# Row statistics carried with the scattered rows, an overflow block prepared earlier, and products of values and output weights moved forward

### Which function is being tuned?

```python
# 3rd feed-forward: top 2 of 8 experts, silu(g) * u @ down, weighted
# 4th attention: 16 query heads, 4 key/value heads of 64, 77 keys, rotary
K, V = kv @ Wk, kv @ Wv                 # per head; Q and K are rotated
out = softmax(Q @ K.T * scale + bias) @ V   # heads joined
x = x + out @ Wo
# 4th feed-forward, on layernorm(x)
eid  = argmax(softmax(xf @ router_w + router_b))
rank = position of the token in its expert's queue
valid = rank < 320
y_tok = relu(buf[e] @ w1[e] + b1[e]) @ w2[e] + b2[e]   # for valid tokens
yov   = relu(xf @ ow1 + ob1) @ ow2 + ob2               # for the others
x = x + where(valid, y_tok, yov)
```

### What was edited?

In `moe3`, VectorE writes each token's mean and inverse deviation into two tail columns before the scatter, and the statistics after the loads (a chain of small operations and a square root on ScalarE) go. The first overflow block is normalised and transposed beside the last expert. In `middle`, the products of values and output weights come before the key transposes, one bank at a time in three banks, all evicted by ScalarE (before: pairs, one bank by VectorE, one by ScalarE); 36 warming products follow. In `attn_gqa` the first tile's rotary sum moves from GpSimd to VectorE, 12 warming products follow the first query products, and two of the result loads are issued ahead of the value loads.

```diff
+            nv.tensor_copy(tails[:, :, MEAN], c.mean[:, :])
+            nv.tensor_copy(tails[:, :, RSTD], c.rstd[:, :])
...
-            def stats(e):
...
+            def normal_rows(e):
                 dve.wait_ge(x_in[e % 4], 16 * (e // 4 + 1))
...
+                for j in range(3 - e % 2):
+                    row = block_of(e, j)
+                    last = nv.tensor_scalar(XL[:, j, :], row[:, 0:D], row[:, MEAN:MEAN + 1], row[:, RSTD:RSTD + 1],
                                             ALU.subtract, ALU.mult)
...
-                if e + 2 < E3:
-                    stats(e + 2)
+                else:
+                    dve.wait_ge(s["ox_in"], 16)
+                    over_normal(0)
+                    over_copy(0)
...
-            slot_std(0)
-            slot_std(1)
...
                 if e + 1 < E3:
                     x_transpose(e + 1)
+                else:
+                    over_transpose(0)
                 outputs(e)
...
-            pe.wait_ge(s["y_ok"], NCH)
-            over_transpose(0)
...
                 over_transpose(n + 1)
                 wait(pe, s["oy_ok"], n)
+                if is_static(n):
+                    pe.wait_ge(s["y_ok"], NCH - 1)
```

```diff
+        pe.wait_ge(s["vT_ok"], 2)
+        pe.wait_ge(s["g_in"], 16 * 5)
+        pe.wait_ge(s["slot_ok"], 2)
+        for n in range(8):
+            b, m = n // 4, n % 4
+            for o in range(2):
+                rows = slice(o * DH, (o + 1) * DH)
+                wait(pe, s["vw_ok"], 2 * n + o - 2)
+                nt.matmul(bank_vw[(2 * n + o) % 3][0:SK, :], VT[rows, m, b * SK:(b + 1) * SK],
+                          Wo3[rows, 2 * m:2 * m + 2, :].rearrange("p a n -> p (a n)"), start=True, stop=True).then_inc(s["vw_ps"], 1)
         for b in range(B):
             pe.wait_ge(s["kr_ok"], 2 * B if b else 2)
...
-        pe.wait_ge(s["vwa_ok"], 8)
-        pe.wait_ge(s["vwd_ok"], 8)
+        keep_warm(c, c.ps[5], 36)
+        pe.wait_ge(s["vw_ok"], 16)
+        pe.wait_ge(s["kb_ok"], 2 * B)
```

```diff
+            expert_results(c, sp, j + 2)
             sp.dma_start(VW[:, j, 0:NB - 1, :], c.vw_dram[j, 0:(NB - 1) * P, :].rearrange("(j p) n -> p j n", p=P)
...
-            expert_results(c, sp, j + 2)
...
-            if inside(t + 1):
+            if inside(t + 1) and t + 1 >= 1:
...
+            if i < 1:
+                dve.wait_ge(s["roped"], i + 1)
+                nv.tensor_tensor(qr[:, :], t1[:, :], t2[:, :], ALU.add).then_inc(s["rope_ok"], 1)
...
-        for t in range(-2, NT + 1):
+        step(-2, 2)
+        keep_warm(c, c.ps[0], 12)
+        for t in range(-1, NT + 1):
```

More of the change, by code:

```diff
@@ L1042, in middle @@
     vw_dram = c.vw_dram
-    bank_k, bank_vT, bank_kT = c.ps[0], [c.ps[1], c.ps[2]], [c.ps[3], c.ps[0]]
+    bank_vw = [c.ps[1], c.ps[2], c.ps[3]]
+    bank_k, bank_vT, bank_kT = c.ps[0], [c.ps[1], c.ps[2]], [c.ps[4], c.ps[0]]
     s = sems(c, "m_", "chain", "ve_ok", "std_ok", "norm_in", "router_in", "w_in", "xc_ok", "sc_ok",
@@ L1048, in middle @@
              "rank_ps", "slot_ok", "table_ok", "scat", "wm_ps", "wm_ok", "bT_ps", "bT_ok", "gu_ps", "sig_ok", "sg_ok",
-             "hid_ok", "hT_ps", "hT_ok", "y_ps", "y_ok", "ne_ok", "idx_ok", "g_in", "k_ps", "vT_ps", "vT_ok", "kr_ok", "krT_ps", "vw_ps", "vwa_ok", "vwd_ok",
+             "hid_ok", "hT_ps", "hT_ok", "y_ps", "y_ok", "ne_ok", "idx_ok", "g_in", "k_ps", "vT_ps", "vT_ok", "kr_ok", "krT_ps", "vw_ps", "vw_ok", "kb_ok",
              "vw_out", "pz_ok", "hm_ok")
@@ L1094, in store_values @@
         def store_values(n):
-            sp.wait_ge(s["vwa_ok"], n + 1)
-            sp.wait_ge(s["vwd_ok"], n + 1)
+            sp.wait_ge(s["vw_ok"], 2 * n + 2)
             h = slice(4 * (n % 4), 4 * (n % 4) + 4)
@@ L1455, in _ @@
                 nv.tensor_tensor(KR[:, b, :, o, :], a1[b], a2[b], ALU.add).then_inc(s["kr_ok"], 1)
[L1456 to L1460, removed]
         def hidden(b):
@@ L1644, in _ @@
                           ).then_inc(s["vT_ok"], 1)
+        for n in range(8):
+            h = 4 * (n % 4)
+            for o in range(2):
+                act.wait_ge(s["vw_ps"], 2 * n + o + 1)
+                na.activation(VWs[n // 4][:, h + o:h + o + 3:2, :],
+                              bank_vw[(2 * n + o) % 3][0:SK, :].rearrange("k (a n) -> k a n", a=2), ACT.Copy
+                              ).then_inc(s["vw_ok"], 1)
         act.wait_ge(s["hm_ok"], 1)
@@ L1649, in _ @@
                 na.activation(c.gKB[:, b, :, o, :], bank_kT[b][:, 0:G * SK].rearrange("p (g k) -> p g k", k=SK), ACT.Identity,
[L1650 to L1657, removed]
+                              scale=hmask_scaled[:, o:o + 1]).then_inc(s["kb_ok"], 1)
         bT_copy(0)
@@ L1859, in _ @@
             last.then_inc(s["krT_ps"], 1)
+        pe.wait_ge(s["wm_ok"], 4 * KC)
         pe.wait_ge(s["table_ok"], 1)
[L1861 to L1872, removed]
-        pe.wait_ge(s["vwa_ok"], 8)
-        pe.wait_ge(s["vwd_ok"], 8)
+        keep_warm(c, c.ps[5], 36)
+        pe.wait_ge(s["vw_ok"], 16)
+        pe.wait_ge(s["kb_ok"], 2 * B)
         def transpose(b):
@@ L2241 @@
 C2 = CAP - 2 * P
+MEAN, RSTD = D + 1, D + 2
 TOKEN_ORDER = [2 * q + b for b in range(B) for q in range(NT // B)]
@@ L2266, in moe3 @@
     XL = sb(c, "x_XL", [P, 3, D])
-    sst = sb(c, "x_sst", [P, 3 * 6])
-    smean, sve, sstd, srstd = (sb(c, "x_" + n, [P, 3]) for n in ("smean", "sve", "sstd", "srstd"))
     xT = [sb(c, f"x_xT{b}", [P, KC, CAP]) for b in range(2)]
@@ L2278, in moe3 @@
              "w_in", "ow_in", "w1a_in", "w1b_in", "w2a_in", "w2b_in", "x0_in", "x1_in", "x2_in", "x3_in", "xt0_in", "xt1_in",
-             "ox_in", "sv_ok", "ss_ok", "xl_ok", "xT_ps", "xT_ok", "h_ps", "h_ok", "y_ps", "y_ok", "y_set",
-             "y0_out", "y1_out", "y2_out", "osv_ok", "oss_ok", "oxl_ok", "oT_ps", "oT_ok", "oh_ps", "ohid_ok", "oy_ps",
+             "ox_in", "xl_ok", "xT_ps", "xT_ok", "h_ps", "h_ok", "y_ps", "y_ok", "y_set",
+             "y0_out", "y1_out", "y2_out", "oxl_ok", "oT_ps", "oT_ok", "oh_ps", "ohid_ok", "oy_ps",
              "oy_set", "o_seen", "oy_ok", "o_out")
@@ L2392, in _ @@
             chain = Chain(dve, s["chain"])
-            nv.tensor_copy(c.x[:, :].rearrange("p (i n) -> p i n", n=XW)[:, :, D].bitcast(I32), c.ids[:, :])
+            tails = c.x[:, :].rearrange("p (i n) -> p i n", n=XW)
+            nv.tensor_copy(tails[:, :, D].bitcast(I32), c.ids[:, :])
             dve_rstd(c, dve, chain, s["ve_ok"], s["std_ok"])
+            nv.tensor_copy(tails[:, :, MEAN], c.mean[:, :])
+            nv.tensor_copy(tails[:, :, RSTD], c.rstd[:, :])
             for k, i in enumerate(TOKEN_ORDER):
@@ L2451, in _, with block_of @@
             nv.tensor_scalar(nbi[:, :], nbf[:, 1:2], 2.0, None, ALU.max).then_inc(s["nb_ok"], 1)
+            def block_of(e, j):
+                return X[e % 4][:, j, :] if j < 2 else X3[e // 2 % 2][:, :]
             def rows_of(e, j):
[L2454 to L2468, removed]
-            def stats(e):
+                return block_of(e, j)[:, 0:D]
+            def normal_rows(e):
                 dve.wait_ge(x_in[e % 4], 16 * (e // 4 + 1))
@@ L2473, in stats @@
                     dve.wait_ge(xt_in[e // 2 % 2], 32 * (e // 4 + 1))
[L2474 to L2482, removed]
                 wait(dve, s["xT_ps"], e)
-                chain(nv.reciprocal(srstd[:, 0:nblk], sstd[:, 0:nblk]))
-                for j in range(nblk):
-                    last = nv.tensor_scalar(XL[:, j, :], rows_of(e, j), smean[:, j:j + 1], srstd[:, j:j + 1],
+                for j in range(3 - e % 2):
+                    row = block_of(e, j)
+                    last = nv.tensor_scalar(XL[:, j, :], row[:, 0:D], row[:, MEAN:MEAN + 1], row[:, RSTD:RSTD + 1],
                                             ALU.subtract, ALU.mult)
@@ L2509, in finish, with over_rows, over_normal, over_copy @@
                 nv.tensor_tensor(y[:, :], y[:, :], rows, ALU.add).then_inc(s["y_ok"], 1)
-            stats(0)
+            def over_rows(n):
+                return Xo[:, ds(n * XW, D)]
+            def over_normal(n):
+                wait(dve, s["oT_ps"], n)
+                nv.tensor_scalar(XLo[:, :], over_rows(n), Xo[:, ds(n * XW + MEAN, 1)], Xo[:, ds(n * XW + RSTD, 1)],
+                                 ALU.subtract, ALU.mult).then_inc(s["oxl_ok"], 1)
+            def over_copy(n):
+                dve.wait_ge(s["oT_ps"], n + 1)
+                nv.tensor_copy(xTo[:, :], c.ps[0][:, 0:D]).then_inc(s["oT_ok"], 1)
             normal_rows(0)
-            stats(1)
             x_copy(0)
@@ L2523, in _ @@
                     finish(third(e // 2), [(e - 1, slice(0, C2)), (e, slice(C2, P))], rows_of(e - 1, 2))
[L2524 to L2542, removed]
             def over_finish(n):
@@ L2551, in over_finish @@
                 nv.tensor_tensor(yo[:, :], yo[:, :], over_rows(n), ALU.add).then_inc(s["oy_ok"], 1)
[L2552 to L2557, removed]
             def over_step(n):
```

(11 more changed lines are left out.)

### What did one profiled run look like?

The page is one execution under the profiler, slowest core; times in us unless marked ns, Lnnn a source line. Parts: engine busy times, 40 slices in busy tenths (PEclk is TensorE's granted clock), DMA queues, the critical chain, the costliest instruction groups (busy, mean ns, idle before and its releaser), DMA issues. The chain is left out here.

```text
span 1071.4 us, 17147 instructions
## 1 busy us (share of the span) xinstructions
PE 906.0 (85%) x5755; PEld 646.2 (60%) x5755; DVE 741.2 (69%) x1709; ACT 376.4 (35%) x856; POOL 385.1 (36%) x283
## 2 busy tenths in 40 slices
PE   3899979999899967864799689999998409999987
PEld 2677744444577755632478357777776207777776
DVE  5788857989688869776477689999875622243133
ACT  2466540000255547731355143434333203122212
POOL 1566503333466724246155223333332140111111
PEclk9899989999989997967899999999999759999999
DMA  5000079999200009012365641111110762633200
GB/s 171 1 1 0 1 234 292 314 328 327 101 1 1 0 8 252 1 51 95 98 196 162 217 138 48 48 48 48 48 48 1 246 218 80 196 108 132 87 11 18
DMA packets 87257, 117.14 MB, mean 109 GB/s; under 512 B 12464, under 2 KB 75949, under 8 KB 86781
## 3 DMA queue, kind: packets, MB, share of 16 engines
q1 hardware_dynamic: 77455, 88.15, 27.2%
q10 hardware_dynamic: 4408, 15.46, 4.3%
q0 software_dynamic: 5328, 12.70, 3.3%
HBM read 68.08 MB, written 50.16 MB: 110 GB/s over the span
## 5 line engine op out<-in xcount | busy, mean ns | idle before, releaser
L925 PE MATMUL psum<-m_W,lnT 128*128 128x512 f32 x256 | 114.3, 598 | 0.0
L405 POOL TENSOR_TENSOR prob<-prob,a_rden 128x1232 f32<-128x1232 f32 x32 | 71.9, 2248 | 80.0 <-DVE a_rden L477 80.0
L925 PEld LDWEIGHTS psum<-m_W,lnT 128*128 128x128 f32 x256 | 47.2, 190 | 58.3 <-issue 57.0
L2210 PE MATMUL psum<-g_VW,pT 128*128 128x256 f32 (+1 forms) x320 | 73.4, 384 | 1.6 <-ACT pT L2129 1.6
L2688 PE MATMUL psum<-x_xT,x_w 128*128 128x320 f32 x256 | 72.2, 441 | 1.5 <-DVE x_xT L2495 1.5
L910 POOL TENSOR_TENSOR m_masked<-m_rel,m_mrow 128x1232 f32<-128x1232 f32 x16 | 42.9, 2684 | 77.5 <-DMA masked_bias<-m_masked 60.3
L2366 POOL DMA_INDIRECT out_x<-x_yt,x_X x20 | 19.7, 985 | 140.5 <-DVE x_yt L2509 139.9
L2210 PEld LDWEIGHTS psum<-g_VW,pT 128*128 128x128 f32 (+1 forms) x320 | 59.5, 190 | 12.6 <-ACT pT L2129 5.1
L1968 POOL TENSOR_TENSOR prob<-prob,g_rden 128x1232 f32<-128x1232 f32 x16 | 36.0, 2248 | 83.9 <-DVE g_rden L2066 83.9
L2688 PEld LDWEIGHTS psum<-x_xT,x_w 128*128 128x128 f32 x256 | 49.2, 194 | 22.9 <-issue 4.2
L1965 POOL TENSOR_TENSOR g_qr<-g_t 128x1024 f32<-128x1024 f32 x16 | 37.7, 2357 | 70.5 <-DVE g_t L2036 70.5
(11 more groups left out here) (445 smaller groups left out, 2076.7 us busy)
## 6 DMA issues: line engine op xcount, KB each, us to landing
routed_rows<-hole SPq DMA_DIRECT2D x8, 2210.0 KB, 33.9
masked_bias<-m_masked ACTq DMA_DIRECT2D x16, 616.0 KB, 7.8
g_bias<-masked_bias SPq DMA_DIRECT2D x16, 616.0 KB, 3.8
x_w<-in_L_ffn_w SPq DMA_DIRECT2D x16, 512.0 KB, 4.7
x_w<-in_L_ffn_w SPq DMA_DIRECT2D x8, 1024.0 KB, 8.2
m_xb<-routed_rows SPq DMA_DIRECT2D x39, 130.0 KB
m_rel<-in_rel_bias ACTq DMA_DIRECT2D x8, 616.0 KB, 10.3
expert_rows<-hole SPq DMA_DIRECT2D x1, 4680.0 KB, 35.8
```

The lines of the kernel that those rows point to most:

```text
L405: nc.gpsimd.tensor_tensor(heads(c.prob[b]), heads(c.prob[b]), rden[b][:, :].unsqueeze(2).to_broadcast([P, H, SK]), ALU.mult).then_inc(norm ...
L925: last = nt.matmul(c.ps[p][:, :], c.lnT[b][:, k * P:(k + 1) * P], W[:, k, p * 512:(p + 1) * 512], start=(k == 0), stop=(k == KC - 1))
L2210: last = nt.matmul(bank_y[:, 0:D], c.pT[b][0:w, j * P:(j + 1) * P], VW[0:w, b, j, :], start=(j == 0), stop=(j == NB - 1))
```

### How long did it take before?

| what | us |
|---|---|
| median of 3 runs | 1073.14 (1072.47 to 1075.15) |
| the profiled execution's own time | 1073.24 |
| its span | 1071.4 |
| TensorE busy | 906.0 (85%) |
| VectorE busy | 741.2 (69%) |
| ScalarE busy | 376.4 (35%) |
| GpSimd busy | 385.1 (36%) |

### What did the forecast say?

TensorE is already back to back inside the long loops, so only time at the three changed hand-overs counts. Gains of 6.5 + 2 + 2.9 - 0.3 + 6.2 = 17.3 us give 1056 us, range 1051 to 1063.

### What happened to the run time?

New time over old: 0.9845, so faster.

The changed kernel takes 1057.26 us (median of 6 runs, 1055.78 to 1068.12) against 1076.08 us for the kernel before in the same comparisons: a ratio of 0.9845, 95% interval 0.9804 to 0.9886. It is faster by about 19 us between the medians, 17 by the ratio. The profiled execution of the changed kernel took 1068.12 us itself (span 1066.3 us), far above that median, so its page shows less than the usual gain; a second profile of the same kernel follows among the experiments.

The account below looks back on a forecast made before the run.

Parts of the forecast that it names:

- End of the last stage: Last expert to first overflow block: preparing that block beside the last expert removes TensorE's pause and slow first product, saving 6.2 us.
- Start of the last stage: Expert stage, between the first rows landing at 877.3 and normalising at 880.22: 2.9 us of statistics vanish.
- Two column copies: Expert stage: two small column copies, added by the change, cost some 0.3 us.
- Attention stage: Attention start: first rotation's sum about 1.2 us on VectorE against 2.33 on GpSimd, TensorE kept warm; 2 us gained.
- Middle stage: Middle stage: output-weight products hidden behind VectorE's work, ScalarE keeping pace, warming products ending near 515; first block 516.5, 5.5 us gained.
- The 1 us for first blocks at half speed: Middle stage: a further 1 us gained for first blocks that ran at half speed in the kernel before.
- a way to a slower kernel: Middle stage: TensorE stays at half clock, first block at about 538, 16 us later; 1078 us; chance of slower 0.02.

### Why was the prediction right, and where steps of it missed?

The forecast was 1056 us, within 1051 to 1063; measured were 1057.26 us. The main cause is that hand-overs at which TensorE waited became shorter, and their gains add up: some 5.4 us before the first routed block of the middle stage, 3.1 at the start of the attention stage, 3.0 at the start of the last stage and 6.5 at its end. The last stage's part alone took 0.9911 of the time, the middle stage's alone 0.9922, the attention stage's alone 0.9964: reductions of 0.89, 0.78 and 0.36 per cent, together 2.0, against 1.55 (1.1 to 2.0) for all of them and 1.6 (1.1 to 2.1) in the runs taken beside the parts. Each part is known to some 0.3 per cent, so the sum agrees within the noise. The changed kernel was profiled twice, in an execution of 1068 us and then in one of 1057 us, called the second profile here.

- **End of the last stage, forecast 6.2 us: right.** Before, TensorE stopped at 1029.1 us, waited for the last results, the statistics, the normalised rows and their transposes, restarted at 1034.0, and ran the first overflow product in 5.46 us. Prepared beside the last expert, that block starts with no pause and takes 3.84 us; from the last expert's products to the last overflow product it is 29.2 us instead of 35.7, so 6.5 us less.
- **Start of the last stage, forecast 2.9 us: right.** From the load's issue to the first expert's product it is 7.8 instead of 10.8 us, since the statistics are gone. The first expert's products took 11.5 and 11.7 us in the two profiles of the changed kernel and 10.5 before, but the runs do not show this as a price of the change: with this part alone they took 10.3 us, and with the attention stage's part alone, where the start of the last stage is the old one, 11.5. In all of these they begin at the lower of TensorE's two clocks (granted 0.50 of full speed, 1.2 GHz, over the first 2 us), and how long it lasts differs from one execution to the next.
- **Two column copies, forecast 0.3 us: not visible.** They take 0.18 and 0.17 us on VectorE in the second profile. From the attention's last product to the expert rows' load it is 41.4 us before, 41.6 with the last stage's part alone and 41.2 in the second profile.
- **Attention stage, forecast 2 us: undersized.** Counted from the first tile's transpose, the first scores come 3.0 to 3.1 us earlier. The sum costs 1.23 us on VectorE instead of 2.33 on GpSimd. The Trainium skill, GPSIMD Engine Reference, section Engine selection, gives an elementwise operation on two inputs to VectorE and puts GpSimd at about twice the time; the trace agrees with 2.33 against 1.23 us. The forecast left less than a microsecond for the clock, and the transposes (1.97 to 1.09 us) and query products (4.28 to 3.60) gave 1.6. The transposes ran at a granted clock of 0.50 before and of 1.00 with this part; they took 1.97 us in all three profiles without it and 1.09 in all five with it. How much of this the 12 warming products do, and how much the earlier sum, is not shown: no run leaves out the 12 products, or the moved result loads, alone.
- **Middle stage, forecast 5.5 us for the first block: right in size, wrong in the step that leads there.** The forecast had ScalarE's copies keep pace and the 36 warming products set the end near 515 us. The products were issued in time, but their results were copied late: in the second profile ScalarE's last four evictions came 2.1 to 2.9 us apart, and its key copies ended at 517.6 us. Without the 36 warming products the first block started at the same distance from the load of its rows, 3.5 us instead of 3.7, after TensorE had idled for 12.3 us. With the second half of the row scatters held back the evictions ran at 0.9 us. That the forecast's 5.5 us fit the measured 5.4 is luck: the late key copies end 2.0 us after the load of the first rows is issued (517.6 and 515.6 us), and the forecast had the warming products end 2.1 us after it (515 and 512.9). With that load as the only wait, as when the scatters were held back, the block would start another 1.6 us sooner (2.0 instead of 3.7 us behind it).
- **The 1 us for first blocks at half speed: not shown.** The forecast took it from one trace of the kernel before, whose first gate products ran at a granted clock of 0.50 and took 2.07 us. In two other executions with the old middle stage, those with the last stage's or the attention stage's part alone, they ran at 1.00 and took 1.13 us, as in the changed kernel, so the old middle stage does not always start its blocks slowly. The blocks up to the first read of results took 76.2, 73.8 and 78.6 us in these three executions, and 74.1 us in the second profile. In the changed kernel itself the warming products do keep the clock: without them the first gate products, after the idle 12.3 us, took 2.07 us at a granted clock of 0.50, and the blocks 75.8 us. The Trainium skill, TensorE: Matmul & The Clock Gate, section What's actually happening, says that "the default state is throttled, and activity releases the throttle"; the trace agrees, with the lower clock after the idle 12.3 us and the full one after warming products.

The second profile adds up. The four changed hand-overs gained 5.4 + 3.1 + 3.0 + 6.5 = 18.0 us, where the forecast had 16.6 for them. Three more terms differ as much between executions that share the code of their stretch: 2.1 us gained in the routed blocks, 1.2 lost in the first expert's products and 2.7 in a later start (first row load at 515.6 against 512.9 us, of which 2.4 us were there at the first scatter, ahead of the changed code). Together that is 16.2; the spans differ by 16.0 (1071.4 and 1055.4).

The forecast also named a way to a slower kernel: TensorE at half clock, so that the products last until 519 us and the first block starts near 538. It did show in part in the execution profiled first, which took 1068 us. There the values' eviction began 2.2 us after TensorE's last product for them, the lag set in at the eighth product instead of the thirteenth, and TensorE, starved, had a granted clock of 0.57 of full speed from 505 to 525 us. The products lasted until 519.9 us and the key copies until 522.5. The warming products then ran until 530 us and did set the start: the first block came 14.3 us behind the load of its rows, 10.6 later than in the execution of 1057 us. That is nearly all that separates the two; the difference of their spans is 10.9. Of the ten executions of the changed kernel three took over 1064 us (1064.5, 1067.6 and 1068.1); only the last was profiled, so whether the others have the same cause is open.

### What carries over to other kernels?

Where TensorE is back to back inside the loops, look for what it waits for between them, and prepare the first block of the next loop beside the last block of this one: the 6.5 us came from moving one normalisation and one transpose, with statistics that were there already. Values that an earlier stage has worked out can ride in spare columns of rows that travel anyway. Before adding warming products, find the wait that ends last behind them: here leaving 36 out changed nothing that the runs could resolve (0.9837 of the time against 0.9839), and in the execution of 1068 us they held the first block back. A gain that is read from the clock in one trace should be checked in a second trace. Work that others wait for can lag beside a burst of scatters; but holding the scatters back is no cure where their rows are waited for too: with their second half held back the kernel took 1069 us in its one execution.

### What did the runs show of the hardware?

Results of TensorE were copied late while GpSimd's row scatters ran. In the second profile of the changed kernel the last product of values and output weights was issued by 506.9 us and its copy started at 512.35; the eight key transposes were issued by 508 us and their copies started at 515.3 and 516.7; after the scatters (the last is issued at 512.9) the first block's copy followed its transpose within 0.5 us. In the kernel before, ScalarE and VectorE start their evictions of one pair at the same moment, 3.5 us after the pair before, so the lag is not ScalarE's own:

```profile
512.10 0.59 ACT L1655 ACTIVATE lnk<-psum 77x512 f32<-77x512 f32 x1 [2.94 <-DMA m_rel<-in_rel_bias]
```

```profile
512.10 0.69 DVE L1459 COPY lnk<-psum 77x512 f32<-77x512 f32 x1 [2.84 <-DMA m_rel<-in_rel_bias]
```

With the second half of the scatters held back the lag was gone, in the one execution taken. What in the scatters causes it, whether the products themselves ended late or only the word of it came late, and why it sets in only some 9 to 12 us after their second half began, no run here tells.

The time before the changed stages also moves: the last product of values in the second attention block starts between 393.4 and 398.3 us in the profiles shown, though the code up to there is the same in all of them. A gain of 3 us is therefore read better from distances inside a trace than from the totals.
